# Three second-layer states turned through DRAM, the last layer moved back, and both ends re-ordered

### Which function is being tuned?

```python
h = jnp.maximum(_layernorm(x, axis=-1), 0.0)      # x: (64, 128, 128), 64 graphs of 128 nodes
A = (adj != 0).astype(x.dtype)
for i in range(3):                                # three layers, the same GRU weights
    m = jnp.einsum('bnd,de->bne', h, weight[i])
    aggr = jnp.einsum('bst,bsd->btd', A, m)
    gi = aggr @ w_ih.T + b_ih
    gh = h @ w_hh.T + b_hh
    r = sigmoid(i_r + h_r)
    z = sigmoid(i_z + h_z)
    n = tanh(i_n + r * h_n)
    h = (1.0 - z) * n + z * h
return x + h
```

### Which lines change?

- `ORDER`: from group 11 on the third layer follows one group later; near the end (3,12) stands between (2,14) and (2,15).
- `BOUNCED_STATES`: (2,10), (2,11) and (2,12) are added. They are turned by VectorE, written in the same step and read back in the step behind that, as the others are.
- The last item: VectorE alone forms the kept part, at full width and into `ps_turn`, tanh and the fresh part are one operation each in a free PSUM bank, and only the result is in halves.
- The beginning: `gate_constants` goes behind `first_parts0_lo`, the low weights of gate N go ahead of `u_lo` in step 0, the high half of the nodes of group 3 goes ahead of `state_hi`, and in step 3 the mean and variance and the first statistics go to the end of VectorE's step.

```diff
--- before.py
+++ after.py
@@ -34,9 +34,13 @@
 
 
 
+
+LATE = 11
 ORDER = ([(1, 0), (1, 1), (1, 2), (2, 0), (1, 3), (2, 1), (3, 0)]
-         + [i for g in range(4, GROUPS) for i in ((1, g), (2, g - 2), (3, g - 3))]
-         + [(2, GROUPS - 2), (2, GROUPS - 1)] + [(3, g) for g in range(GROUPS - 3, GROUPS)])
+         + [i for g in range(4, LATE) for i in ((1, g), (2, g - 2), (3, g - 3))]
+         + [(1, LATE), (2, LATE - 2)]
+         + [i for g in range(LATE + 1, GROUPS) for i in ((1, g), (2, g - 2), (3, g - 4))]
+         + [(2, GROUPS - 2), (3, GROUPS - 4), (2, GROUPS - 1)] + [(3, g) for g in range(GROUPS - 3, GROUPS)])
 ITEMS = len(ORDER)
 AT = {item: n for n, item in enumerate(ORDER)}
 
@@ -45,7 +49,7 @@
 
 TURNED_FIRST = range(5)
 BOUNCED_FIRST = [g for g in range(GROUPS) if g not in TURNED_FIRST]
-BOUNCED_STATES = [(1, g) for g in range(4, GROUPS - 1)]
+BOUNCED_STATES = [(1, g) for g in range(4, GROUPS - 1)] + [(2, g) for g in range(LATE - 1, LATE + 2)]
 TURNED_STATES = [i for i in ORDER if i[0] < LAYERS and i not in BOUNCED_STATES]
 
 
@@ -181,7 +185,7 @@
         s_zero, s_ident, s_ident16, s_idle, s_half, s_scale, s_bias = (
             sem("s_zero"), sem("s_ident"), sem("s_ident16"), sem("s_idle"), sem("s_half"), sem("s_scale"),
             sem("s_bias"))
-        s_top, s_kept_last = sem("s_top"), sem("s_kept_last")
+        s_top = sem("s_top")
         s_prod, s_rows, s_wturn, s_whi, s_wlo = (
             [sem(f"{n}{g}") for g in range(GATES)] for n in ("s_prod", "s_rows", "s_wturn", "s_whi", "s_wlo"))
 
@@ -573,10 +577,9 @@
                 act.wait_ge(s_pn, n + 1)
                 bank = ps_n[n % 2]
 
-                for cols in [slice(0, N)] if n < ITEMS - 1 else [half_of(0), half_of(1)]:
-                    to = bank if n < ITEMS - 1 else r_sb
-                    act.activation(to[:, cols], bank[:, cols], ACT.Tanh,
-                                   bias=bias_ih[:, NN:NN + 1], scale=back_scale[:, NN:NN + 1]).then_inc(s_tanh, 1)
+                to = bank if n < ITEMS - 1 else ps_r[(n - 1) % 2]
+                act.activation(to[:, :], bank[:, :], ACT.Tanh,
+                               bias=bias_ih[:, NN:NN + 1], scale=back_scale[:, NN:NN + 1]).then_inc(s_tanh, 1)
 
             def u_hi(it):
                 n = AT[it]
@@ -607,6 +610,7 @@
                 for g in at_step(NORM_B, m):
                     if NORM_A[g] < m and g == 3:
                         normalise(g, (2, 3))
+                        nodes0_hi(g)
                 if b2 is not None and b2[0] < LAYERS:
                     state_hi(b2)
                 for what in at_step(TURN, m):
@@ -618,7 +622,8 @@
                 for g in at_step(NORM_A, m):
                     normalise(g, (0, 1) if NORM_B[g] > m else range(GPG))
                 for g in at_step(NODES0_HI, m):
-                    nodes0_hi(g)
+                    if g != 3:
+                        nodes0_hi(g)
                 if b1 is not None:
                     gate_n(b1)
                 if it is not None:
@@ -773,42 +778,36 @@
                                       ALU.subtract).then_inc(s_state, 1)
 
 
+
             def last_kept():
                 n = ITEMS - 1
                 g = GROUPS - 1
-                cols = half_of(1)
                 dve.wait_ge(s_z, n + 1)
-                dve.tensor_tensor(kept[:, n % 2, cols], z_sb[:, n % 2, cols], state[:, LAYERS - 1, g % SLOTS, cols],
-                                  ALU.mult).then_inc(s_kept_last, 1)
-
-            def last_with_x(half):
+                dve.tensor_tensor(ps_turn[:, :], z_sb[:, n % 2, :], state[:, LAYERS - 1, g % SLOTS, :],
+                                  ALU.mult).then_inc(s_kept, 1)
+
+            def last_with_x():
+                g = GROUPS - 1
+                dve.wait_ge(s_kept, ITEMS)
+                dve.wait_ge(s_xt[g % SLOTS], (g // SLOTS + 1) * 16)
+                dve.scalar_tensor_tensor(out=kept[:, (ITEMS - 1) % 2, :], in0=ps_turn[:, :], scalar=1.0 / H_SCALE,
+                                         in1=x_turned[:, g % SLOTS, :], op0=ALU.mult, op1=ALU.add).then_inc(s_with_x, 1)
+
+            def last_fresh():
                 n = ITEMS - 1
-                g = GROUPS - 1
-                cols = half_of(half)
-                if half == 1:
-                    dve.wait_ge(s_kept_last, 1)
-                else:
-                    dve.wait_ge(s_kept, n + 1)
-                dve.wait_ge(s_xt[g % SLOTS], (g // SLOTS + 1) * 16)
-                t = kept[:, n % 2, cols]
-                dve.scalar_tensor_tensor(out=t, in0=t, scalar=1.0 / H_SCALE, in1=x_turned[:, g % SLOTS, cols],
-                                         op0=ALU.mult, op1=ALU.add).then_inc(s_with_x, 1)
-
-            def last_fresh(half):
-                n = ITEMS - 1
-                cols = half_of(half)
-                dve.wait_ge(s_tanh, n + 1 + half)
-                dve.scalar_tensor_tensor(out=r_sb[:, cols], in0=z_sb[:, n % 2, cols], scalar=1.0, in1=r_sb[:, cols],
+                t = ps_r[(n - 1) % 2][:, :]
+                dve.wait_ge(s_tanh, n + 1)
+                dve.scalar_tensor_tensor(out=t, in0=z_sb[:, n % 2, :], scalar=1.0, in1=t,
                                          op0=ALU.subtract, op1=ALU.mult).then_inc(s_fresh, 1)
 
             def last_result(half):
                 n = ITEMS - 1
                 g = GROUPS - 1
                 cols = half_of(half)
-                dve.wait_ge(s_fresh, n + 1 + half)
-                dve.wait_ge(s_with_x, g + 2)
+                dve.wait_ge(s_fresh, n + 1)
+                dve.wait_ge(s_with_x, g + 1)
                 dve.wait_ge(s_store[g % SLOTS], g // SLOTS * 16)
-                dve.tensor_tensor(result[:, g % SLOTS, cols], kept[:, n % 2, cols], r_sb[:, cols],
+                dve.tensor_tensor(result[:, g % SLOTS, cols], kept[:, n % 2, cols], ps_r[(n - 1) % 2][:, cols],
                                   ALU.subtract).then_inc(s_state, 1)
 
             def with_x(it):
@@ -840,6 +839,11 @@
                 dve.transpose(flipped[:, k % SLOTS, :].rearrange("p (i a s) -> p i a s", i=GPG, s=Q),
                               src.rearrange("p (a s i) -> p i a s", i=GPG, s=Q)).then_inc(s_flip, 1)
 
+            def first_statistics(m):
+                for g in at_step(STATS_A, m):
+                    if STATS_B[g] > m:
+                        norm_stats(g, range(2))
+
             def step(m, back):
                 it, b1, b2, _ = back
                 if b2 is not None and it is not None:
@@ -848,10 +852,10 @@
                     reset_part(b1)
                 if b2 is not None and b2 != ORDER[-1] and it is None:
                     new_state(b2)
+                if m == 0:
+                    weights_lo(NN)
                 if it is not None:
                     u_lo(it)
-                if m == 0:
-                    weights_lo(NN)
                 for what in sorted(at_step(FLIP, m), key=BOUNCE_NO.get):
                     flip(what)
                 for g in at_step(STATS_B, m):
@@ -862,11 +866,10 @@
                     norm_moments(g)
                     if NODES0_LO[3] == m:
                         nodes0_lo(3)
-                    if g in TURNED_FIRST:
+                    elif g in TURNED_FIRST:
                         mean_and_variance(g)
-                for g in at_step(STATS_A, m):
-                    if STATS_B[g] > m:
-                        norm_stats(g, range(2))
+                if NODES0_LO[3] != m:
+                    first_statistics(m)
                 for g in at_step(ADJACENCY, m):
                     if g > 1:
                         adjacency(g)
@@ -881,16 +884,15 @@
                         parts0(g)
                 if b1 == ORDER[-1]:
                     last_kept()
-                    last_with_x(1)
-                    last_with_x(0)
+                    last_with_x()
                 elif b1 is not None and b1[0] == LAYERS:
                     with_x(b1)
                 for what in at_step(TURN, m):
                     if what in COPY_FIRST:
                         turned_nodes(what)
                 if b1 == ORDER[-1]:
+                    last_fresh()
                     for half in range(2):
-                        last_fresh(half)
                         last_result(half)
                 elif b1 is not None:
                     fresh_part(b1)
@@ -900,6 +902,11 @@
                 for g in at_step(TURN0, m):
                     if g not in TURN0_EARLY:
                         parts0(g)
+                if NODES0_LO[3] == m:
+
+                    for g in at_step(STATS_B, m):
+                        mean_and_variance(g)
+                    first_statistics(m)
 
             setup()
             norm_stats(0, range(GPG))
@@ -912,9 +919,9 @@
             norm_moments(1)
             mean_and_variance(1)
             scaled_input_rows(R)
-            gate_constants()
             nodes0_lo(0)
             first_parts0_lo()
+            gate_constants()
             weights_lo(R)
```

(5 more changed lines are left out.)

### What does the profiler show before the change?

The page is one execution under the profiler, slowest core; times in us unless marked ns, Lnnn a source line. Parts: engine busy times, 40 slices in busy tenths (PEclk is TensorE's granted clock), DMA queues, the critical chain, the costliest instruction groups (busy, mean ns, idle before and its releaser), DMA issues. The chain is left out here.

```text
span 241.0 us, 4679 instructions
## 1 busy us (share of the span) xinstructions
PE 230.8 (96%) x1487; PEld 120.7 (50%) x1487; DVE 201.9 (84%) x425; ACT 194.1 (81%) x328; POOL 160.8 (67%) x173
## 2 busy tenths in 40 slices
PE   7799989999999999999999999999999999999981
PEld 3445545554454555454454555454554555554530
DVE  2999998888989989797979899797969678585786
ACT  2698888999899898889899898889876776776662
POOL 1857778797977958686868869676648265344521
PEclk9999999999999999999999999999999999999999
DMA  6945230206776655466557456545456643301012
GB/s 227 337 150 166 93 132 3 88 6 157 232 130 199 103 178 113 91 198 107 155 90 212 72 156 153 149 100 80 131 87 174 90 131 43 133 3 44 3 45 87
DMA packets 64936, 29.21 MB, mean 121 GB/s; under 512 B 47888, under 2 KB 53904, under 8 KB 64912
## 3 DMA queue, kind: packets, MB, share of 16 engines
q1 hardware_dynamic: 64624, 28.32, 46.7%
q10 hardware_dynamic: 288, 0.59, 0.8%
HBM read 18.94 MB, written 9.96 MB: 120 GB/s over the span
## 5 line engine op out<-in xcount | busy, mean ns | idle before, releaser
L982 POOL TENSOR_TENSOR kept<-z_sb,state 128x512 f32<-128x512 f32 (+1 forms) x48 | 60.7, 1265 | 58.0 <-ACT z_sb L561 50.6
L578 ACT ACTIVATE ps_n<-ps_n,w_hid_sb,back_scale 128x512 f32<-128x512 f32 x47 | 35.2, 750 | 31.2 <-PE ps_n L454 31.1
L756 DVE SCALAR_TENSOR_TENSOR ps_n<-z_sb,ps_n 128x512 f32<-128x512 f32 x47 | 32.3, 688 | 25.5 <-ACT ps_n L578 25.4
L561 ACT ACTIVATE z_sb<-ps_z,gate_bias,back_scale 128x512 f32<-128x512 f32 x48 | 37.3, 778 | 1.4 <-PE ps_z L360 1.4
L988 POOL TENSOR_TENSOR parts<-state,parts 128x512 f16<-128x512 f32 x32 | 37.3, 1166 | 1.4 <-ACT parts L590 1.4
L568 ACT ACTIVATE r_sb<-ps_r,gate_bias,back_scale 128x512 f32<-128x512 f32 x48 | 37.0, 772 | 0.2 <-PE ps_r L360 0.2
L749 DVE SCALAR_TENSOR_TENSOR ps_n<-ps_n,bhn_scaled,r_sb 128x512 f32<-128x512 f32 x48 | 36.0, 750 | 0.0
L742 DVE SCALAR_TENSOR_TENSOR u<-ps_u,u 128x512 f16<-128x512 f32 x48 | 32.6, 679 | 0.1
L543 ACT ACTIVATE normed<-x_all,shift,inv_std 128x128 f32<-128x128 f32 x64 | 27.8, 501 | 4.9 <-POOL shift L959 4.9
L584 ACT ACTIVATE u<-ps_u 128x512 f16<-128x512 f32 x48 | 28.9, 602 | 1.9 <-PE ps_u L401 1.8
L400 PE MATMUL ps_u<-adj_one,nodes 128*128 128x128 f16 x192 | 26.6, 219 | 0.0
(11 more groups left out here) (113 smaller groups left out, 540.6 us busy)
## 6 DMA issues: line engine op xcount, KB each, us to landing
bounce<-flipped SPq DMA_DIRECT2D x88, 64.0 KB, 2.9
x_all<-in_x_n SPq DMA_DIRECT2D x16, 256.0 KB, 3.6
adj_int<-in_adj SPq DMA_DIRECT2D x16, 256.0 KB, 4.0
x_turned<-in_x_f SPq DMA_DIRECT2D x16, 256.0 KB, 3.5
out_h<-result SPq DMA_DIRECT2D x15, 256.0 KB, 3.1
parts<-bounce SPq DMA_DIRECT2D x11, 256.0 KB, 2.8
nodes<-bounce SPq DMA_DIRECT2D x11, 256.0 KB, 2.8
w_in_sb<-in_w_in ACTq DMA_DIRECT2D x1, 384.0 KB, 4.2
```

Of the source, the lines that this page charges most:

```text
L561: act.activation(z_sb[:, n % 2, :], ps_z[n % 2][:, :], ACT.Sigmoid, bias=gate_bias[:, Z:Z + 1], scale=back_scale[:, Z:Z + 1]).then_inc(s_z, 1)
L578: act.activation(to[:, cols], bank[:, cols], ACT.Tanh, bias=bias_ih[:, NN:NN + 1], scale=back_scale[:, NN:NN + 1]).then_inc(s_tanh, 1)
L756: dve.scalar_tensor_tensor(out=ps_n[n % 2][:, :], in0=z_sb[:, n % 2, :], scalar=1.0, in1=ps_n[n % 2][:, :], op0=ALU.subtract, op1=ALU.mult ...
L982: pool.tensor_tensor(kept[:, n % 2, cols], z_sb[:, n % 2, cols], state[:, layer - 1, g % SLOTS, cols], ALU.mult).then_inc(s_kept, 1)
```

### How long did it take before?

| | |
|---|---|
| median of 3 runs | 243.34 us (243.31 to 243.35) |
| the profiled execution | 242.84 us, span 241.0 us |
| TensorE (PE) busy | 230.8 us, 96% of the span |
| VectorE (DVE) busy | 201.9 us, 84% |
| ScalarE (ACT) busy | 194.1 us, 81% |
| GpSimd (POOL) busy | 160.8 us, 67% |
| granted TensorE clock | 0.998 |
| copy of a turned state by ScalarE (line 596) | x15, 1037 ns median |
| copy of a turned state by VectorE (line 827) | x6, 692 ns median |
| block turn by VectorE (line 840) | x22, 1234 ns |
| write of a turned block row set to DRAM, issue to landing | 2.9 us median |
| read of a state back from DRAM, issue to landing | 2.8 us median |

### What was expected?

The prediction took TensorE's work to bound the kernel where the change acts. Turns 1.35, start 0.3 and end 0.4 us sum to 2.05 us, so 243.34 - 2.05 = 241.3 us, range 240.4 to 242.4 us.

### Faster or slower?

Change in run time: +3.7%.

The changed kernel took 252.38 us (median of 4 runs, 251.66 to 253.19) beside 243.34 us (243.31 to 243.39) of the kernel before: a ratio of 1.0369, 95% interval 1.035 to 1.0387. It is 9.0 us slower where 2 us faster was forecast. The profiled execution took 252.73 us, with a span of 250.9 us.

A forecast was written before the change was run, and what follows sets the result against it.

The forecast's parts named there:

- TensorE sets the pace: From 170 to 210 us TensorE is busy throughout, so TensorE work removed counts there, not latency.
- a lead of seven or six steps: In the delayed last layer, write and read back get seven or six steps instead of four; no TensorE wait expected.
- The three turns: States (2,10) to (2,12) no longer turned by TensorE: 0.45 us each, 1.35 us saved, all on the path.
- the strongest way to slower: At group 11, closer first layers make TensorE wait for u or a late state; slower had chance 0.05.
- one missed step: In the closing up at group 11, one missed step costs up to about 4 us, ending at 245.
- the rival: The closing up at group 11 makes the kernel slower, ending at 245 us; chance of slower 0.05.
- The start: Group 3's nodes leave VectorE earlier, 0.4 us gained; moved constants return about 0.1 us; net 0.3 us.
- The end: VectorE's last chain ends at about 238.4 instead of 238.81 us, and the last store comes 0.4 us earlier.
- the prediction's four half operations: At the old kernel's end, VectorE runs kept from 235.61, then four half operations ending at 238.81 us.

### Why was the prediction wrong?

The main cause of the measured outcome is a queue that runs in order. The change sends three more states through DRAM, so eight states are turned this way within nine steps of the kernel, and SyncE's program waits for each write to land before it reads that state back and issues the next write. That took about 6.2 us for each write of a layer 1 or 2 state and 4.4 us for one of layer 0, with 4.33 us for each item (one layer of one group of four graphs; there are 48, counted from 0). So the writes fell behind, until one began 7.9 us after its data was ready, and four aggregations of TensorE waited 6.1 us in all. Two runs show it. With the three states turned by TensorE again the kernel took 246.0 us instead of 252.4. With the same states through DRAM, and only the reads back of the crowded stretch issued a step later, it took 245.4 us. A second loss, 2.5 us, is the new order's, and a third is at the start, 2.3 us in the profile.

Point by point:

- The prediction held that TensorE sets the pace, so that only its work counts. That was right for the kernel before; it was carried over to a changed kernel that has a second resource. The busy times of the engines were the only capacities compared, and the queue of transfer issues has none in that list. The step that failed is the one that put TensorE's waits at nothing because each state has a lead of seven or six steps, as layer 1's states have. The lead of one state was sized, not the number of states that use the queue in it; the waits measured 6.1 us, two of them for states of layer 1 that had the same lead before. The size was to be had before: there a write of layer 0 and its read back held the queue mostly for 4.4 us, one of layer 1 for 5.4 to 6.8 us, together 10 to 11 of the 13.4 us of three items; a third makes about 15 to 18 us, which is an estimate from these figures.
- The three turns were to save 1.35 us. The price of one was right: an item that holds a turn takes 4.78 us and one that holds none 4.33, and items 31 to 39, which lost two turns, came 0.90 us nearer. The third saving lies inside the stretch that waited. With the reads back fitted, the kernel with the three states through DRAM took 0.64 us less than with the three turned by TensorE, 0.97 us less from item 31 to 44.
- The closing up of the order at group 11 was named as the strongest way to slower, with no share in the sum. It costs 2.5 us in the profile: with the new order alone the kernel took 245.6 us beside 243.3, near the 245 that was given for one missed step. What TensorE waited for was not what was named, neither `u` nor a state read back late: the order brings statistics and normalisation work a step earlier, beside another group's adjacency conversion and last-layer sum, and there VectorE's conversion went from 0.40 to 1.09 us and its sum from 0.67 to 1.65 us, next to full tiles on GpSimd. With that work left in its old steps, items 24 to 31 took no longer than before, and 1.4 of the 2.3 us of the whole kernel came back. The term that should have been in the sum was written into the rival.
- The start was to bring 0.3 us and lost 2.26 us in the profile. About 0.36 us of this is not the change: with the new order alone, whose start is the old one, the first item also came 0.36 us later than in the profile before, where the first product began at 4.97 us; in all seven other profiles it began at 5.25 to 5.37. The wait for the nodes of group 3 did go (0.61 us before, none after), and items 4 and 5 came 0.66 us nearer. But moving the gate constants had not been priced for what they had kept apart. Without those 0.3 us VectorE's subtraction with two inputs began together with GpSimd's second weight scaling, which took 1.11 us instead of 0.61; TensorE's next transposes came later, and the granted clock went from 1.00 to 0.50, that is from 2.4 to 1.2 GHz, from about 12.2 to 15.7 us. With the constants put back alone the kernel took 251.4 us instead of 252.4, and the scaling 0.61 us at a clock of 1.00. The move does not do this each time: in two other runs that kept it, VectorE's subtraction began 0.3 us behind the start of that scaling, which stayed at 0.6 us, and the clock stayed at 1.00. The rest was read from the traces only and not tried alone: the mean and variance now stand at the end of step 3, GpSimd's inverse follows later and so does a low half of a state, for which TensorE waited 1.1 us in front of item 6.
- The end was to bring 0.4 us. VectorE's last operation did end 7.43 us after item 47's mark (248.55 - 241.12) instead of 7.82 us, 0.39 us less; the span kept 0.2 us of it. The mechanism and its size were right up to the last store, though the old chain held two half-width sums (1.16 us together) that the prediction's four half operations leave out.

The sum by the profiled executions: start +2.3, order at items 24 to 31 +2.5, two turns between items 31 and 39 -0.9, items 39 to 44 +6.3 against the same stretch with the new order alone (waits of about 6.8 less the third turn), end -0.2; together 9.9 us with rounding.

### What carries over to other kernels?

A queue that waits for its own transfers is a resource with a capacity, though no busy time shows it. Before more transfers are put on it, add up what one costs from issue to the issue that follows its wait, and multiply by how many fall into a period of the pipeline. A read back belongs as far behind its write as its user allows, so that the queue doesn't stand still for the landing; but not further, and the distance has to be taken for each user: with every read back a step later the kernel took 250.3 us, with only the crowded ones 245.4.

When an order is shifted, the helpers of other groups shift with it: list for each step what it holds before and after. A short operation between two longer ones of VectorE can be what keeps them off GpSimd's, and moving it away may cost more than its length.

### What did the runs show of the hardware?

- VectorE and GpSimd ran slower beside each other on the same shapes, by 1.8 to 2.7 times: a sum of two SBUF tiles 0.67 us or 1.65, an int32 to fp16 conversion 0.40 or 1.09, GpSimd's row scaling 0.61 or 1.11. The Trainium skill, "GPSIMD Engine Reference", section "1. Specifications", says that GpSimd's SBUF interfaces are shared with VectorE and contended by VectorE instructions with two SBUF inputs or in a two-port mode. The trace agrees for the sum and the scaling; the conversion has one input, and no row shows in which mode it ran.
- The granted clock can fall within a start whose gaps are only a little longer. With the last matmul that only fills TensorE's time ended at 9.3 us in both, the kernel before with the new order alone, whose second scaling took 0.61 us, kept 1.00, and the changed kernel, with transposes at 12.09 us instead of 11.66, went to 0.50. The changed kernel's own runs spread over 1.5 us (251.66 to 253.19), those of the kernel before, in the same comparison, over 0.08 us, and over 0.7 and 0.9 us in the two later ones. In two runs that kept the changed start the clock stayed at 1.00; there the fill had ended 0.7 to 0.8 us later (9.92 and 10.10 us), and the second scaling was short as well, so no run parts the two.
- Four issues of a state's write took 2.5 to 4.0 us of the queue (one 0.55 to 1.43 us), about as long as the landing itself, 2.5 to 4.0 us.
